# The probabilities of the context attention transposed by DMA in two halves, and not by TensorE

**Profile.** How to read it: one execution, slowest core, us unless ns; L and a number is a source line. 1 busy time by engine, 2 the same in 40 slices (tenths; PEclk the granted TensorE clock), 3 DMA queues, 4 the chain that set the end, 5 groups by cost and what they waited for, 6 DMA issues and landing times. The chain is left out here.

```text
span 1366.9 us, 23772 instructions
## 1 busy us (share of the span) xinstructions
PE 1292.6 (95%) x8014; PEld 716.3 (52%) x8014; DVE 974.8 (71%) x1987; ACT 675.6 (49%) x1411; POOL 135.7 (10%) x112
## 2 busy tenths in 40 slices
PE   7999999999999999999999878877679999999998
PEld 3455555555555555555555434433356666666664
DVE  6597666766676666666667778877888666656667
ACT  4664444444444444444444333343456766676662
POOL 0100000000000000000000045532081000000022
PEclk9999999999999999999999999988789999999999
DMA  7233131212222221313133030000085756566563
GB/s 279 94 123 124 61 123 63 121 70 114 84 100 93 91 107 77 117 67 123 61 125 121 31 137 1 1 1 2 32 305 222 266 222 226 204 231 253 222 214 126
DMA packets 35791, 172.08 MB, mean 126 GB/s; under 512 B 6008, under 2 KB 6520, under 8 KB 18593
## 3 DMA queue, kind: packets, MB, share of 16 engines
q1 hardware_dynamic: 33184, 164.31, 32.1%
q0 software_dynamic: 2560, 7.15, 1.6%
HBM read 158.53 MB, written 14.16 MB: 126 GB/s over the span
## 5 line engine op out<-in xcount | busy, mean ns | idle before, releaser
L72 PE MATMUL bank<-arena_sb 128*128 128x512 f16 (+2 forms) x1840 | 634.6, 345 | 5.1 <-DVE arena_sb L1061 2.5
L74 PE MATMUL bank<-arena_sb 128*128 128x512 f16 (+2 forms) x1840 | 634.5, 345 | 0.0
L73 PE MATMUL bank<-arena_sb 128*128 128x512 f16 (+2 forms) x1840 | 634.5, 345 | 0.0
L74 PEld LDWEIGHTS bank<-arena_sb 128*128 128x128 f16 (+1 forms) x1840 | 180.2, 98 | 156.8
L72 PEld LDWEIGHTS bank<-arena_sb 128*128 128x128 f16 (+1 forms) x1840 | 180.0, 98 | 151.5 <-issue 8.4
L73 PEld LDWEIGHTS bank<-arena_sb 128*128 128x128 f16 (+1 forms) x1840 | 180.1, 98 | 142.8
L433 ACT ACTIVATE arena_sb<-bank 128x512 f16<-128x512 f32 x128 | 76.4, 597 | 310.3 <-PE bank L716 310.2
L596 DVE SCALAR_TENSOR_TENSOR XN_sb<-XN_sb,arena_sb,bank 128x512 f32 (+1 forms) x128 | 95.6, 747 | 123.2 <-PE bank L74 123.2
L1751 DVE SCALAR_TENSOR_TENSOR arena_sb<-arena_sb 128x512 f16<-128x512 f32 x256 | 157.9, 684 | 15.5 <-ACT arena_sb L1610 8.8
L616 DVE TENSOR_REDUCE arena_sb<-bank 128x1 f32<-128x512 f32 x128 | 88.5, 691 | 46.5 <-PE bank L74 46.3
L843 POOL TENSOR_TENSOR arena_sb<-arena_sb 128x256 f32<-128x256 f32 x32 | 35.1, 1126 | 760.5 <-DMA arena_sb<-q_sin 746.1
(11 more groups left out here) (218 smaller groups left out, 1282.4 us busy)
## 6 DMA issues: line engine op xcount, KB each, us to landing
arena_sb<-fc SPq DMA_DIRECT2D x64, 1024.0 KB, 5.1
arena_sb<-ctx_t SPq DMA_DIRECT2D x32, 1024.0 KB, 4.8
arena_sb<-ctx_n SPq DMA_DIRECT2D x32, 1024.0 KB, 6.8
arena_sb<-w SPq DMA_DIRECT2D x5, 1024.0 KB, 8.8
disp<-arena_sb SPq DMA_DIRECT2D x16, 256.0 KB, 8.8
arena_sb<-disp SPq DMA_DIRECT2D x7, 512.0 KB, 5.7
expert_out<-arena_sb SPq DMA_DIRECT2D x7, 512.0 KB, 3.3
arena_sb<-fc_b SPq DMA_DIRECT2D x8, 256.0 KB, 3.3
```

The lines of the kernel that those rows point to most:

```text
L72: pe.matmul(out, left_hi, right_hi, start=first, stop=False)
L73: pe.matmul(out, left_hi, right_lo, start=False, stop=False)
L74: return pe.matmul(out, left_lo, right_hi, start=False, stop=last)
```

**Timings so far.**

| what | value |
|---|---|
| time, median of 3 runs | 1366.25 us (1365.06 to 1368.2) |
| the profiled execution | 1369.03 us, span 1366.9 us |
| granted clock of TensorE, mean of the span | 0.974 of full speed |
| TensorE busy | 1292.6 us (95%) |
| VectorE busy | 974.8 us (71%) |
| ScalarE busy | 675.6 us (49%) |
| GpSimd busy | 135.7 us (10%) |
| DMA, q1 (issued by SyncE) | 164.31 MB, 32.1% of 16 engines' span |

**Task.**

```python
def _L0_xattn_ref(ix, iother, W, b):
    ex = jnp.einsum('bld,ed->ble', ix, W) + b
    eother = jnp.einsum('bld,ed->ble', iother, W) + b
    scores = jnp.einsum('bld,bmd->blm', ex, eother)
    attn = jax.nn.softmax(scores, axis=-1)
    aligned = jnp.einsum('blm,bmd->bld', attn, iother)
    return aligned

x = x + _L0_xattn_ref(_layernorm(x, axis=-1), ctx_1024, L0_xattn_W, L0_xattn_b)
x = x + _L0_attn_ref(_layernorm(x, axis=-1), ...)
x = x + _L0_ffn_ref(_layernorm(x, axis=-1), ...)
```

**Modification.** SyncE now issues two transposing DMAs a unit, from SBUF to SBUF: they turn the high half of the probabilities, and then the low half, in f16. The halves are made before the turn, from `prob`, in `weighed` (two buffers); the turned halves land in `pt` (four buffers, `TURNS`). The four transposes of TensorE and their bank are gone, and the scores run three units ahead of the product (`LEAD`), not two. The loads of the context and of the later weights move from SyncE to GpSimd, in an order written out without a loop, with a few waits ahead of the first ones.

```diff
def perceiver_layer(nc, t):
-    ARENA = 29 * 1024
+    ARENA = 30368
...
+    LEAD = 3
+    TURNS = 4
...
-    pt_hi = arena.take([2 * 4, P], F16)
-    pt_lo = arena.take([2 * 4, P], F16)
+    weighed = arena.take([2, 2 * CHUNK], F16)
+    pt = arena.take([TURNS * 8, P], F16)
...
     def steps(engine, slot):
...
-        for j in range(-2, PAIR):
+        for j in range(-LEAD, PAIR):
...
+    def within_turns(i, place):
...
+        if not within(i, place):
+            return None
+        return 32 * (PAIR // TURNS * i + place // TURNS + 1)
...
-            "score", "cmax", "mnew", "nbias", "drop", "alpha", "prob", "pt_psum", "pt_hi", "pt_lo",
+            "score", "cmax", "mnew", "nbias", "drop", "alpha", "prob", "p_hi", "p_lo",
+            "pt_in0", "pt_in1", "pt_in2", "pt_in3",
...
-            def rows(name, i):
-                if isinstance(i, int):
-                    return t[name][i]
-                return t[name][bass.ds(i, 1), :, :, :].rearrange("a p k m -> (a p) k m")
...
-            def chunk(i, parity):
-                sp.dma_start(ctx_t[:, parity, :, :], rows("ctx_t", i)).then_inc(sem[f"ct_in{parity}"], 16)
-                sp.dma_start(ctx_n[:, parity, :, :], rows("ctx_n", i)).then_inc(sem[f"cn_in{parity}"], 16)
-            def next_chunk(i, parity):
-                for part in ("ct_hi", "ct_lo", "cn_hi", "cn_lo"):
-                    sp.wait_ge(sem[part], (2 * i + parity - 1) * KD)
-                chunk(2 * i + parity, parity)
...
-            def weight(n):
-                if n == 1:
-                    sp.wait_ge(sem["wx_lo"], KD)
-                elif n:
-                    sp.wait_ge(sem["w_hi"], KD * (n - 1))
-                    sp.wait_ge(sem["w_lo"], KD * (n - 1))
-                sp.dma_start(raw_w[:, 1 - n % 2, :, :], t["w5"][n]).then_inc(sem[f"raw_in{n % 2}"], 16)
-            chunk(0, 0)
...
-            chunk(1, 1)
-            weight(0)
-            weight(1)
-            next_chunk(1, 0)
-            weight(2)
-            weight(3)
-            next_chunk(1, 1)
-            weight(4)
-            with sp.Fori(2, PAIRS) as i:
-                for parity in range(2):
-                    next_chunk(i, parity)
+            for v in range(UNITS):
+                m, turn = v % 2, v % TURNS
+                sp.wait_ge(sem["p_hi"], v + 1)
+                wait(sp, sem["av"], v - TURNS + 1)
+                sp.dma_start_transpose(pt[:, 8 * turn:8 * turn + 4, :], weighed[:, m, 0:CHUNK])\
+                    .then_inc(sem[f"pt_in{turn}"], 16)
+                sp.wait_ge(sem["p_lo"], v + 1)
+                sp.dma_start_transpose(pt[:, 8 * turn + 4:8 * turn + 8, :], weighed[:, m, CHUNK:2 * CHUNK])\
+                    .then_inc(sem[f"pt_in{turn}"], 16)
...
         def _(pool):
...
+            def chunk(i):
+                if i >= 2:
+                    for part in ("ct_hi", "ct_lo", "cn_hi", "cn_lo"):
+                        pool.wait_ge(sem[part], (i - 1) * KD)
+                pool.dma_start(ctx_t[:, i % 2, :, :], t["ctx_t"][i]).then_inc(sem[f"ct_in{i % 2}"], 16)
+                pool.dma_start(ctx_n[:, i % 2, :, :], t["ctx_n"][i]).then_inc(sem[f"cn_in{i % 2}"], 16)
...
+            def weight(n):
+                if n == 1:
+                    pool.wait_ge(sem["wx_lo"], KD)
+                elif n:
+                    pool.wait_ge(sem["w_hi"], KD * (n - 1))
+                    pool.wait_ge(sem["w_lo"], KD * (n - 1))
+                pool.dma_start(raw_w[:, 1 - n % 2, :, :], t["w5"][n]).then_inc(sem[f"raw_in{n % 2}"], 16)
+            pool.wait_ge(sem["x_in2"], 16)
+            chunk(0)
+            pool.wait_ge(sem[f"x_in{LT}"], 16)
+            chunk(1)
+            weight(0)
+            weight(1)
...
+            chunk(2)
+            weight(2)
+            weight(3)
+            chunk(3)
+            weight(4)
+            for i in range(4, BATCH * CHUNKS):
+                chunk(i)
...
         @block.scalar
...
         def _(act):
...
             def slot(i, j):
-                if isinstance(i, int) and i == 0:
+                if isinstance(i, int) and i == 0 and j >= -2:
...
-                if within(i, j + 2 + LT):
-                    t_high(*split_piece(i, j + 2))
+                if within(i, j + LEAD + LT):
+                    t_high(*split_piece(i, j + LEAD))
...
-                v = PAIR * i + j + 1
-                if within(i, j + 1):
-                    m = (j + 1) % 2
-                    act.wait_ge(sem["pt_psum"], v + 1)
-                    wait(act, sem["av"], v - 1)
-                    act.activation(pt_hi[:, 4 * m:4 * m + 4, :], tp[2 + m][:, :, :], ACT.Copy,
-                                   scale=P_SCALE).then_inc(sem["pt_hi"], 1)
-                v = PAIR * i + j + 2
-                if within(i, j + 2):
-                    m, q, new = (j + 2) % 2, (j + 2) % 4, (j + 2) // LT % 2
+                v = PAIR * i + j + LEAD
+                if within(i, j + LEAD):
+                    m, q = (j + LEAD) % 2, (j + LEAD) % 4
...
-                    wait(act, sem["pt_psum"], v - 1)
+                    wait(act, sem["p_lo"], v - 1)
...
+                    act.wait_ge(sem["prob"], v + 1)
+                    turned = within_turns(i, j + LEAD - 2)
+                    if turned is not None:
+                        act.wait_ge(sem[f"pt_in{(j + LEAD - 2) % TURNS}"], turned)
+                    act.activation(weighed[:, m, 0:CHUNK], prob[:, m, :], ACT.Copy,
+                                   scale=P_SCALE).then_inc(sem["p_hi"], 1)
...
-                if isinstance(i, int) and i == 0:
+                v = PAIR * i + j + LEAD - 1
+                if within(i, j + LEAD - 1):
+                    m = (j + LEAD - 1) % 2
+                    dve.wait_ge(sem["p_hi"], v + 1)
+                    dve.scalar_tensor_tensor(out=weighed[:, m, CHUNK:2 * CHUNK], in0=prob[:, m, :],
+                                             scalar=P_SCALE, in1=weighed[:, m, 0:CHUNK],
+                                             op0=ALU.mult, op1=ALU.subtract).then_inc(sem["p_lo"], 1)
+                if isinstance(i, int) and i == 0 and j >= -2:
...
-                if within(i, j + 2 + LT):
-                    t_low(*split_piece(i, j + 2))
+                if within(i, j + LEAD + LT):
+                    t_low(*split_piece(i, j + LEAD))
...
-                v = PAIR * i + j + 2
-                if within(i, j + 2):
-                    m, q, new = (j + 2) % 2, (j + 2) % 4, (j + 2) // LT % 2
-                    c = cell(i, j + 2)
+                v = PAIR * i + j + LEAD
+                if within(i, j + LEAD):
+                    m, q, new = (j + LEAD) % 2, (j + LEAD) % 4, (j + LEAD) // LT % 2
+                    c = cell(i, j + LEAD)
...
-                v = PAIR * i + j + 1
-                if within(i, j + 1):
-                    m = (j + 1) % 2
-                    dve.wait_ge(sem["pt_hi"], v + 1)
-                    dve.scalar_tensor_tensor(out=pt_lo[:, 4 * m:4 * m + 4, :], in0=tp[2 + m][:, :, :],
-                                             scalar=P_SCALE, in1=pt_hi[:, 4 * m:4 * m + 4, :],
-                                             op0=ALU.mult, op1=ALU.subtract).then_inc(sem["pt_lo"], 1)
...
             def slot(i, j):
-                v = PAIR * i + j + 2
-                if within(i, j + 2):
-                    m, par = (j + 2) % 2, (j + 2) // LT % 2
-                    if j % LT == LT - 2:
+                v = PAIR * i + j + LEAD
+                if within(i, j + LEAD):
+                    m, par = (j + LEAD) % 2, (j + LEAD) // LT % 2
+                    if (j + LEAD) % LT == 0:
...
-                    q = queries(i, j + 2)
+                    q = queries(i, j + LEAD)
...
-                v = PAIR * i + j + 1
-                if within(i, j + 1):
-                    m = (j + 1) % 2
-                    pe.wait_ge(sem["prob"], v + 1)
-                    if isinstance(i, int) and i == 0 and j == -1:
-                        pe.wait_ge(sem["q"], BATCH * KD)
-                    wait(pe, sem["pt_lo"], v - 1)
-                    for k in range(CHUNK // P):
-                        last = pe.transpose(tp[2 + m][:, k, :], prob[:, m, k * P:(k + 1) * P],
-                                            s["ident"][:, :])
-                    last.then_inc(sem["pt_psum"], 1)
...
-                    m, par = j % 2, j // LT % 2
+                    m, par, turn = j % 2, j // LT % 2, j % TURNS
...
-                    pe.wait_ge(sem["pt_lo"], v + 1)
+                    pe.wait_ge(sem[f"pt_in{turn}"], within_turns(i, j))
...
-                        last = three(pe, bank[4 + m][:, :], pt_hi[:, 4 * m + k, :], pt_lo[:, 4 * m + k, :],
+                        last = three(pe, bank[4 + m][:, :], pt[:, 8 * turn + k, :], pt[:, 8 * turn + 4 + k, :],
```

**Effect.** Faster: a run takes 3.3% less time than it did.

The kernel takes 1321.74 us (median of 4 runs, 1320.26 to 1322.81), and the kernel before, beside it, 1367.0 us: the ratio is 0.9669, with a 95% interval of 0.9653 to 0.9686. That is 45 us less. The profiled execution took 1321.18 us, with a span of 1319.2 us against 1366.9 us: 47.7 us less.

A forecast was written before the change was run, and what follows sets the result against it. The prediction took TensorE to set the pace of the attention over the context, at 5.62 us a unit before and 5.17 after. Its sum was 1366 - 56 + 4 = 1314 us, between 1304 and 1400 us in 8 cases of 10.

The forecast's parts named there:

- 56 us less, 128 units at 0.44 us each: Attention over the context: taking four transposes a unit off TensorE saves 0.44 us in each of 128 units, 56 us.
- Filling the longer pipeline and later loads give back 4 us: Attention over the context: filling the longer pipeline, and loads starting behind GpSimd's waits, may give back some 4 us.
- VectorE's 4.3 us a unit are under 5.17 us: VectorE's part of a unit, the low half and six others, stays about 4.3 us, under TensorE's 5.17 us.
- The transposes move 256 KB a unit at the rate of the loads, 0.7 us of the DMA engines: DMA engines, a quarter busy in the attention: 256 KB more a unit at the loads' rate adds 0.7 us.
- Some 8 us for the DMAs, with a load between them at times: Two units, 10.3 us, less 2 us for making the low half, leave the DMAs some 8 us, sometimes with a context load.
- The strongest way to the slow side: a pair of DMAs at 6 us a unit, 1417 us: One queue's transposing pair taking 6 us would pace the attention: about 1417 us; chance of slower by over 0.2%: 0.36.

**Why the prediction was right, and which term was mis-sized.**

The forecast was 1314 us with a range of 1304 to 1400 us; the kernel took 1321.74 us, and 1367.0 us before. The main cause stands: the four transposes of a unit took 0.44 us of TensorE, which sets the pace of this stage, and the DMAs that replace them lie off the path. With four transposes a unit put back on TensorE and the DMAs kept, the kernel took 1375.04 us, all of the gain gone. The gain was 45 us by the medians and not the forecast 52: the term for what is given back, 4 us, should have been about 12.

- *56 us less, 128 units at 0.44 us each.* The price of a unit was exact where TensorE sets the pace: 5.61 us before and 5.17 us after, over the 118 units from the tenth to the last, which is 52.3 us. But it was applied to all 128 units.
- *Filling the longer pipeline and later loads give back 4 us.* This is the term that was mis-sized, and no row had been given for it. The attention became 44.4 us shorter, by the start of the stage behind it, where 128 x 0.44 is 56.3 us; so 12.0 us were given back. (The two spans differ by 47.7 us, as the unchanged stages behind happened to be 3.4 us shorter in that execution, which is within their scatter.) Of the 12.0 us, 8.7 us lie in the first nine units, which lasted 51.6 us against 46.9 us before: no gain of 4.0 us there, and 4.7 us lost. It was not the loads: from 60 to 120 us no listed wait of an engine was for one. In these units the splits of the later weights share the slots. The low half of the probabilities had been made behind VectorE's maximum with no wait for ScalarE ahead of it; now VectorE waits 0.81 us a slot for the high half, before the rest of its slot, and ScalarE waits for VectorE's maximum, a ring of 5.87 us against TensorE's 5.16 us. With the same work in an order that hides that wait, the slot lasted 4.97 us and the kernel took 1314.96 us, against 1322.05 us for the changed kernel run beside it.
- *The end of the stage*, which the forecast did not look at, gave back 3.6 us: 17.7 us from the last unit's maximum to the next stage, against 14.1 us. SyncE's sixteen stores of zeros, which the stage waits for, had been issued 60 us ahead of its end and now stand behind the last transposes, until 732.6 us; VectorE, done at that time, stood idle for 4.13 us, against 1.25 us before. This is read from the traces and was not tested by a run. The first unit's maximum came 0.3 us earlier, which closes the sum.
- *VectorE's 4.3 us a unit are under 5.17 us.* True of the steady units, which TensorE went on to pace (the 4.3 us are those of the low half and eight other instructions, not six; the sum is right). What failed is that busy time alone was compared, of a unit without the weights: with them VectorE's own work is 5.06 us (5.87 less 0.81), and its wait for ScalarE counts too.
- *The transposes move 256 KB a unit at the rate of the loads, 0.7 us of the DMA engines.* They took 1.4 us (0.70 us for each of 225 transposes), about half the rate of the loads before: in a stretch of 50 us, 2.36 MB in 12.0 us is 197 GB/s, against 4.92 MB in 12.5 us, 394 GB/s. No wait for it shows in the steady units; the engines were 58% busy in that stretch. The Trainium skill, in "Advanced Engine Details and Errata", section "X-Bar Transpose (TRN2)", has transposing DMAs as fast as regular ones and expects 350 to 400 GB/s. This trace does not agree, with 197 GB/s over the engines' busy time in transfers of 128 KB, and the trace decides.
- *Some 8 us for the DMAs, with a load between them at times.* Right in outcome: they landed in 2.5 us in the median and 8.9 us at most, and from 105 to 700 us no listed wait of an engine was put down to them. The room that counts was not looked at: the issues on SyncE's queue, 1.2 us each, 2.4 of 5.16 us in a unit.
- *The strongest way to the slow side: a pair of DMAs at 6 us a unit, 1417 us.* It did not come about with one pair, but it is what happens with two pairs: with each DMA issued twice the unit lasted 5.91 us and the kernel took 1422.08 us. The queue that issues them is the limit then, and not the transfer: it issued without a pause, four in 5.24 us with nothing beside them and in 6.54 us beside context loads.
- *The two halves apart.* With both halves in one DMA the kernel took 1323.62 us (ratio to the kernel before 0.9699, 0.9666 to 0.9732), not to be told from the split. It saves the 0.6 us of a later landing where landings had microseconds to spare.

**What to carry to other kernels.**

When an operation leaves the engine that sets the pace, multiply its price only by the units in which that engine does set the pace; look at the first and last units on their own, where side work shares the slots. Ask this of the kernel after the change: TensorE set the pace of the first units before, and no longer did. When work changes its place in an in-order engine's program, follow the ring of waits through both engines for one unit, since busy time alone does not show a wait that the new place creates. Price a DMA twice, by its transfer and by its issue on the queue: here the issue was the larger, and was the same for 128 KB and 256 KB. And look at what stands behind new work on its queue: the last stores of the stage moved to its very end with it.

**What the runs showed of the hardware that was not expected.**

- The issue of a transposing DMA takes about 1.2 us of SyncE's queue whether it turns 128 KB (medians of 1.191 and 1.267 us) or 256 KB (1.232 us), and up to 2.9 us in the kernel that issued each twice; one that took 2.45 us ran beside two 1 MB loads that another queue had issued. Plain 1 MB loads issued from the same queue in the kernel before took 0.33 and 0.38 us.
- From issue to landing it is 2.5 us for 128 KB and 3.1 us for 256 KB.
- The context loads' time to landing was little longer beside the transposes: 5.1 us in the median against 4.8 us for `ctx_t`, and 7.5 us against 6.8 us for `ctx_n`, though they are also issued by another engine.
- Gaps of TensorE in the first units went along with a lower granted clock at times. In the changed kernel's first trace the gaps were 2.35, 1.42 and 2.50 us, and the 10 us windows that hold the first and the third (60 to 70, 90 to 100) had 0.83 of full speed. In the first of them matmuls started 0.43 us apart from 64.98 to 67.97, the lower level of the clock, and not 0.215 us. In its second trace the gap of 2.34 us left the clock at 1.00, and the window in which one of 3.11 us ended (70 to 80) had 0.83. With the other order of the weights' splits the gaps there were 1.15 us at most (in both of its traces), and the clock of the window from 60 to 120 was 1.00.
